# Convolution stage of a four-stage network: rows normalised three images ahead, relu and low parts first in engine order, half of the second kernel's mixing on VectorE

## The diff under test

The rows of image i+3 instead of i+2 are loaded, turned, normalised and squared while image i is convolved; the transposition back and all that follows stay two images ahead. On ScalarE `relu1` moves to the front and `square` behind `copy_n`; on VectorE `split_act` moves ahead of most of `mix1`, and `row_squares` behind `split_n`. Two of the four bank pairs of the second kernel are mixed on VectorE into `part2`, and TensorE adds that with one matmul per half; `mixers` has two matrices instead of four. On TensorE `turn_rows` moves behind `conv1`, and in `conv2` the two insertions come one tap later.

```diff
@@ SyncE
             def sample(i, q, half, first, left):
-                if left > 1:
-                    load_x(i + 2, q)
+                if left > 3:
+                    load_x(i + 4, q)
...
@@ GpSimd
                 at_least(pool, mixed2, n)
-                nc.gpsimd.tensor_tensor(mixers[:, :, :], twin[:, :].unsqueeze(1).to_broadcast([128, experts // 2, 128]),
-                                        mix_pair[:, :].unsqueeze(2).to_broadcast([128, experts // 2, 128]), ALU.mult
+                nc.gpsimd.tensor_tensor(mixers[:, :, :], twin[:, :].unsqueeze(1).to_broadcast([128, 2, 128]),
+                                        mix_pair[:, 2:4].unsqueeze(2).to_broadcast([128, 2, 128]), ALU.mult
                                         ).then_inc(mixers_ready, 1)
             def sample(i, q, half, first, left):
-                if left > 1:
-                    norm(i + 2)
+                if left > 2:
+                    norm(i + 3)
                 add_residual(i, q, half)
                 if left > 1:
                     make_mixers(i + 2)
@@ ScalarE
             def sample(i, q, half, first, left):
-                if left > 1:
-                    copy_rows(i + 2)
-                    square(i + 2)
                 relu1(i)
+                if left > 2:
+                    copy_rows(i + 3)
                 if not first:
                     copy_out(i - 1, 1 - q, half - 1 + q)
                 if left:
                     w2_high(i + 1, 1 - q)
                 if left > 1:
                     copy_n(i + 2, q)
+                if left > 2:
+                    square(i + 3)
                 if left:
                     w1_high(i + 1, 1 - q)
                 relu2(i)
@@ VectorE
+            def mix2(n):
+                dve.wait_ge(pair_ready, n * 2 + 2)
+                at_least(dve, mixed2, n)
+                nc.vector.tensor_scalar(part2[:, :], bank2[:, 0, :], mix_pair[:, 0:1], None, ALU.mult
+                                        ).then_inc(part2_step, 1)
+                dve.wait_ge(part2_step, n * 2 + 1)
+                nc.vector.scalar_tensor_tensor(part2[:, :], bank2[:, 1, :], mix_pair[:, 1:2], part2[:, :],
+                                               ALU.mult, ALU.add).then_inc(part2_step, 1)
             def sample(i, q, half, first, left):
-                if left > 1:
-                    row_sums(i + 2)
                 if left:
-                    mix1(i + 1, (0, 1))
-                if left > 1:
-                    row_squares(i + 2)
+                    mix2(i + 1)
+                    mix1(i + 1, (0,))
+                split_act(i)
+                if left > 2:
+                    row_sums(i + 3)
                 if left:
-                    mix1(i + 1, (2, 3))
-                split_act(i)
-                if left:
+                    mix1(i + 1, (1, 2, 3))
                     w2_low(i + 1, 1 - q)
                 if left > 1:
                     route(i + 2)
                     split_n(i + 2, q)
+                if left > 2:
+                    row_squares(i + 3)
                 if left:
                     w1_low(i + 1, 1 - q)
                 scale2(i, q)
@@ TensorE
                 pe.wait_ge(mixers_ready, n + 1)
+                pe.wait_ge(part2_step, n * 2 + 2)
                 at_least(pe, w1_ready, n)
                 for h in range(2):
-                    for k in range(experts // 2):
-                        last = nc.tensor.matmul(mix_bank[:, h, 0:cols // 2], mixers[:, k, :],
-                                                bank2[:, k, h * (cols // 2):(h + 1) * (cols // 2)],
-                                                start=k == 0, stop=k == experts // 2 - 1)
+                    span = slice(h * (cols // 2), (h + 1) * (cols // 2))
+                    for k in range(2):
+                        nc.tensor.matmul(mix_bank[:, h, 0:cols // 2], mixers[:, k, :], bank2[:, 2 + k, span],
+                                         start=k == 0, stop=False)
+                    last = nc.tensor.matmul(mix_bank[:, h, 0:cols // 2], twin[:, :], part2[:, span], start=False, stop=True)
                 last.then_inc(mixed2, 1)
...
-                convolve(c2_bank, bordered2, w2_hi[q], w2_lo[q], range(2))
+                convolve(c2_bank, bordered2, w2_hi[q], w2_lo[q], range(3))
                 if left > 1:
                     turn_normed(i + 2)
-                convolve(c2_bank, bordered2, w2_hi[q], w2_lo[q], range(2, 5))
+                convolve(c2_bank, bordered2, w2_hi[q], w2_lo[q], range(3, 6))
                 if left:
                     mix1(i + 1)
-                convolve(c2_bank, bordered2, w2_hi[q], w2_lo[q], range(5, taps)).then_inc(c2_done, 1)
+                convolve(c2_bank, bordered2, w2_hi[q], w2_lo[q], range(6, taps)).then_inc(c2_done, 1)
...
             def sample(i, q, half, first, left):
-                if left > 1:
-                    turn_rows(i + 2, q, half + 1)
                 conv1(i, q)
+                if left > 2:
+                    turn_rows(i + 3, 1 - q, half + (1 + q))
                 if not first:
                     turn_out(i - 1)
                 if left:
```

More of the change, by code:

```diff
@@ L26, in over_samples @@
     for i in range(2):
-        body(i, i, 0, i == 0, min(3, samples - 1 - i))
+        body(i, i, 0, i == 0, min(4, samples - 1 - i))
     if samples > 6:
@@ L30, in over_samples @@
             for parity in range(2):
-                body(half * 2 + parity, parity, half, False, 3)
+                body(half * 2 + parity, parity, half, False, 4)
     if samples > 2:
@@ L760, in conv_stage @@
         mix_pair = sb("mix_pair", [128, experts // 2])
-        mixers = sb("mixers", [128, experts // 2, 128])
-        part1 = sb("part1", [128, cols])
+        mixers = sb("mixers", [128, 2, 128])
+        part1, part2 = sb("part1", [128, cols]), sb("part2", [128, cols])
         w1_hi, w1_lo, w2_hi, w2_lo = ([sb(f"w{n}{q}", [128, cols], F16) for q in range(2)] for n in range(4))
@@ L779, in conv_stage @@
         z_ready, router_mm, logits_ready = sem("z_ready"), sem("router_mm"), sem("logits_ready")
-        pair_ready, mixers_ready = sem("pair_ready"), sem("mixers_ready")
+        pair_ready, mixers_ready, part2_step = sem("pair_ready"), sem("mixers_ready"), sem("part2_step")
         part1_step, mixed1, w1_hi_ready, w1_ready = sem("part1_step"), sem("mixed1"), sem("w1_hi_ready"), sem("w1_ready")
@@ L822, in _ @@
             load_half(0, 0)
+            load_x(2, 0)
+            load_x(3, 1)
             over_samples(sp, samples, sample)
@@ L891, in _ @@
                 make_mixers(n)
+            norm(2)
             over_samples(pool, samples, sample)
@@ L926, in sigmoid @@
                 at_least(act, part1_step, n * 4)
+                at_least(act, part2_step, n * 2)
                 of_parity = logits[:, :].rearrange("p (k e) -> p e k", e=2)
@@ L990, in _ @@
                     w1_high(0, 0)
+            copy_rows(2)
+            square(2)
             act.wait_ge(bn_ready, 1)
@@ L1092, in _ @@
                 if n == 0:
+                    mix2(0)
                     mix1(0, range(4))
@@ L1095, in _ @@
                     w1_low(0, 0)
+            row_sums(2)
+            row_squares(2)
             dve.wait_ge(bn_ready, 1)
@@ L1201, in _ @@
                     mix1(0)
+            turn_rows(2, 0, 1)
             over_samples(pe, samples, sample)
```

## What the kernel has to compute

```python
x = x + _L0_conv_ref(_ln_c(x), ...)

def _cond_conv(x, w_bank, r):
    k = jnp.einsum('be,eoihw->boihw', r, w_bank)      # 8 experts, 3x3, 64 -> 64
    ...
r = jax.nn.sigmoid(jnp.mean(x, axis=(2, 3)) @ router_w.T + router_b)
out = jax.nn.relu(_bn(_cond_conv(x, w1, r), g1, b1, m1, v1))
out = _bn(_cond_conv(out, w2, r), g2, b2, m2, v2)
return jax.nn.relu(out + x)
```

## Where the time went without the edit

| | |
|---|---|
| Time, median of 3 runs (lowest, highest) | 4258.0 us (4256.6, 4259.3) |
| The profiled execution's own time | 4260.0 us |
| Span of the profile | 4258.2 us |
| Busy over the span: TensorE, VectorE, ScalarE, GpSimd | 93%, 60%, 54%, 40% |
| Stretch 150 to 550 us (convolution stage): TensorE, VectorE, ScalarE, GpSimd busy | 365.0, 223.5, 191.8, 194.6 us of 400 |
| Granted TensorE clock in that stretch | 1.00 |
| ScalarE for one image there: copy of the turned image L911, two high parts L914, square L904 | 0.60, 1.20, 0.63 us |
| VectorE: row reduction L1005, first mixing step L1031, further ones L1034 | 0.69, 0.61, 0.82 us |
| GpSimd, `norm` after its second wait: L858, L860, L862, L865 | 0.71, 0.78, 1.65, 1.04 us |
| GpSimd: centring L855, residual sum L872, mixers L878 | 1.61, 1.28, 1.04 us |

### One profiled run, no edit

How to read it: one execution, slowest core, us unless ns; L and a number is a source line. 1 busy time by engine, 2 the same in 40 slices (tenths; PEclk the granted TensorE clock), 3 DMA queues, 4 the chain that set the end, 5 groups by cost and what they waited for, 6 DMA issues and landing times. The chain is left out here.

```text
span 4258.2 us, 90705 instructions
## 1 busy us (share of the span) xinstructions
PE 3969.9 (93%) x28896; PEld 1526.1 (36%) x28896; DVE 2553.1 (60%) x4721; ACT 2288.7 (54%) x4045; POOL 1706.8 (40%) x1762
## 2 busy tenths in 40 slices
PE   6999969999999999999999779999699999999999
PEld 3555533333333333333333234444333333333333
DVE  3555547777777777777777546666444444444443
ACT  3444435555555555555555423222277777777776
POOL 3454424343433334333443323333144444444443
PEclk9999989999999999999999889999799999999999
DMA  1111110000000000000000067777300000000000
GB/s 56 45 47 47 44 54 6 11 11 11 11 11 11 11 6 11 11 11 11 11 10 11 30 100 117 118 119 116 76 16 23 22 22 22 22 22 21 17 21 11
DMA packets 171183, 143.63 MB, mean 34 GB/s; under 512 B 117456, under 2 KB 118416, under 8 KB 170320
## 3 DMA queue, kind: packets, MB, share of 16 engines
q1 hardware_dynamic: 166352, 132.93, 14.9%
q10 hardware_dynamic: 4608, 8.39, 0.7%
HBM read 98.57 MB, written 42.68 MB: 33 GB/s over the span
## 5 line engine op out<-in xcount | busy, mean ns | idle before, releaser
L287 POOL TENSOR_TENSOR F_total<-F_total,F_weighted 128x512 f32<-128x512 f32 x640 | 813.0, 1270 | 1665.1 <-DVE F_weighted L505 1105.4
L630 PE MATMUL F_h_bank<-F_xs,F_w_hi 128*128 128x512 f16 x3072 | 1176.9, 383 | 36.3 <-DVE F_hidden L485 35.8
L631 PE MATMUL F_h_bank<-F_xs,F_w_lo 128*128 128x512 f16 x3072 | 1165.7, 379 | 0.0
L641 PE MATMUL F_o_bank<-F_hidden,F_w_out 128*64 128x512 f32 x4096 | 1048.2, 611 | 1.9 <-ACT F_hidden L350 0.9
L485 DVE TENSOR_TENSOR F_hidden<-F_silu,F_h_bank 128x512 f32<-128x512 f32 x1024 | 697.8, 684 | 442.0 <-ACT F_silu L354 426.2
L350 ACT ACTIVATE F_hidden<-F_h_bank,F_b 128x512 f32<-128x512 f32 x1024 | 674.5, 688 | 274.3 <-PE F_h_bank L631 264.9
L354 ACT ACTIVATE F_silu<-F_h_bank 128x512 f32<-128x512 f32 x1024 | 609.9, 597 | 285.7 <-PE F_h_bank L631 285.2
L342 ACT ACTIVATE F_gate_bc<-F_bc_bank 128x512 f32<-128x512 f32 x768 | 457.4, 596 | 468.4 <-PE F_bc_bank L619 446.8
L630 PEld LDWEIGHTS F_h_bank<-F_xs,F_w_hi 128*128 128x128 f16 x3072 | 298.3, 97 | 601.2 <-issue 182.6
L1456 DVE TENSOR_TENSOR C_products<-C_y_bank,C_t 128x512 f32<-128x512 f32 x512 | 318.1, 684 | 226.6 <-PE C_y_bank L1518 226.6
L641 PEld LDWEIGHTS F_o_bank<-F_hidden,F_w_out 128*64 128x64 f32 x4096 | 225.4, 135 | 476.3 <-issue 356.8
(11 more groups left out here) (161 smaller groups left out, 4270.1 us busy)
## 6 DMA issues: line engine op xcount, KB each, us to landing
C_windows<-padded SPq DMA_DIRECT2D x256, 152.0 KB, 5.7
A_x_cm<-in_x SPq DMA_DIRECT2D x64, 128.0 KB, 2.7
A_x_half<-in_x SPq DMA_DIRECT2D x64, 128.0 KB, 2.7
rows<-A_out SPq DMA_DIRECT2D x32, 256.0 KB, 2.0
F_x<-rows SPq DMA_DIRECT2D x32, 256.0 KB, 2.8
rows<-F_y SPq DMA_DIRECT2D x32, 256.0 KB, 2.8
C_x<-rows ACTq DMA_DIRECT2D x32, 256.0 KB, 3.9
padded<-C_part SPq DMA_DIRECT2D x256, 32.0 KB, 2.1
```

Of the source, the lines that this page charges most:

```text
L287: nc.gpsimd.tensor_tensor(total[:, c, :], total[:, c, :], weighted[:, k % 2, :], ALU.add).then_inc(added, 1)
L630: nc.tensor.matmul(dst, w_hi[m][:, w:w + 128], cols, start=True, stop=False)
L631: nc.tensor.matmul(dst, w_lo[m][:, w:w + 128], cols, start=False, stop=True).then_inc(h2_ready if m else h1_ready, 1)
L641: last = nc.tensor.matmul(o_bank[64 * e:64 * e + 64, kk % 2, :], w_out[:, column(u), :], hidden[:, u % ring, :], start=n < 2, stop=n >= up ...
```

## Expected

TensorE was taken to bound the convolution stage: 17.27 - 1.07 - 0.46 - 1.01 = 14.7 us an image, 15.2 expected with the loop; 2.05 saved by 30 images is 62 us, giving 4196 us, range 4178 to 4222.

## Measured

Faster: a run takes 1.7% less time than it did.

The changed kernel took 4183.3 us (median of 4 runs, 4183.1 to 4185.1) against 4257.3 us before (4 runs, 4255.8 to 4259.3). The ratio is 0.9827, 95% interval 0.9810 to 0.9844: 74 us less. The profiled execution took 4185.1 us, with a span of 4183.3 us.

The account below looks back on a forecast made before the run.

Parts of the forecast that it names:

- TensorE sets the pace and idles in two places, 1.07 and 0.46 us an image; both waits go.: Convolution stage: TensorE paces the 17.27 us image; its waits for low parts (1.07 us) and normalised rows (0.46 us) vanish.
- The low parts of the second image end about 1 us before the mixing.: With relu and low parts first on ScalarE and VectorE, they end about 1 us before mixing does, removing TensorE's wait.
- The shorter mixing gives 1.0 us.: TensorE's mixing, 4.05 us an image, falls from 16 to 12 instructions, so 1.0 us goes.
- VectorE has room for two more operations of 0.61 and 0.82 us.: VectorE gains two operations of 0.61 and 0.82 us an image, but is busy only 9.7 of 17.3 us.
- A loop from the turned rows over ScalarE, VectorE, GpSimd and the mixers has 14.7 us and no slack.: Copies and square 2.6, reduction 0.8, GpSimd 4.5, sum 1.3, mixers 0.5, mixing 3.0, convolution 1.4, transposes 0.6: 14.7 us, no slack.
- Contention stretches it by 0.5 us, to 15.2.: GpSimd slows beside VectorE (1.61 us against 1.04 a pass), so the 14.7 us loop is expected to give 15.2 us.
- The residual sum becomes what the output transposes wait for.: The residual sum, 7.05 us idle before it in the old kernel, queues behind GpSimd's norm and holds up TensorE's output transposes.
- The sum adds the terms up.: TensorE's floor for one image in the convolution stage: 17.27 - 1.07 - 0.46 - 1.01 = 14.7 us.
- The way to a slower kernel, 17.5 us an image by contention.: Loop and wait for w1 stretch an image by contention over 17.5 us, some 3 beyond the loop: 4270 us, chance 0.03.

## Review

### Why the prediction was right, and where its terms were off

The prediction was 4196 us in a range of 4178 to 4222, faster with a chance of 0.94; measured are 4183.3. The direction and the main reasons held, the gain was 74 us instead of 62. Of the 12 us more, about 8 lie in the convolution stage (70 us instead of 62); most of the rest lies in the involution stage, of which the prediction said nothing.

The main cause of the outcome is the new order of the work, with rows normalised three images ahead: it takes away both places in which TensorE waited, 1.07 and 0.46 us an image. With the order alone and the mixing left on TensorE the kernel took 4205.2 us, 53 us less than before. Moving half of the mixing to VectorE on top of that brought 22 us more, of which 17.4 lie in the convolution stage; moved by itself, without the new order, it cost 89 us.

The last 4 us or so stay open. They lie in the involution stage, which the change does not touch: in one profile each it took 554.7, 555.4 and 555.9 us in the three kernels without the moved mixing and 550.8 to 552.4 us in the four with it. Its cause was not tested.

- *TensorE sets the pace and idles in two places, 1.07 and 0.46 us an image; both waits go.* Right. With the order alone an image fell from 17.21 to 15.47 us, with no wait of TensorE left. (The 17.27 us that the prediction started from is the longer of two lengths that alternate, 17.27 and 17.15.) That is 1.74 us where the two waits are 1.53; the other 0.21 us is not in the waits as the profile books them. It is spread over the borders of TensorE's groups: the router's matmuls and the row transposes, for one, took 0.81 us before (324.69 to 325.50) and 0.71 in the new order (0.32 and 0.39).
- *The low parts of the second image end about 1 us before the mixing.* Right: in the changed kernel they end at 311.26 us, and TensorE takes up the second convolution at 312.60.
- *The shorter mixing gives 1.0 us.* On TensorE's timeline it gives 0.93, but the image became only 0.67 shorter, since the mixing now waits 0.26 us longer, for its mixers. With 15.47 us an image before this step, TensorE's own work would be about 14.5 us, less than the 14.7 of the prediction.
- *VectorE has room for two more operations of 0.61 and 0.82 us.* It had room, but less than thought: they took 0.65 and 1.71 us, and VectorE was busy for 12.7 of 14.8 us an image, up from 9.7 of 17.2.
- *A loop from the turned rows over ScalarE, VectorE, GpSimd and the mixers has 14.7 us and no slack.* Right as to the loop: a second power step on GpSimd, 1.65 us, made the kernel 41 us slower (1.38 us an image), though GpSimd idles 6.5 us an image. That its 14.7 us lies so near to the 14.78 of one image is in part luck: the four GpSimd steps came out 1.2 us shorter than entered, the sum and the mixers 1.0 us longer. And what delays the reduction in it is not the square but VectorE's low parts of the turned image, which end 0.4 us later than the square.
- *Contention stretches it by 0.5 us, to 15.2.* This is the term that was mis-sized: the image took 14.80 us. The parts moved in opposite directions. The norm's four last steps were entered with 4.5 us and took 3.29, because the two small ones took 0.20 us each instead of 0.71 and 0.78. The residual sum and the mixers were entered with 1.8 us and took 2.8 with their gap (sum 1.49 us, mixers 1.12). The durations were carried over from the old order, but they depend on what VectorE does at the time. That GpSimd slows beside VectorE was read rightly: the centring of 1.61 us takes 1.04 us at the start of the kernel before, where VectorE is idle.
- *The residual sum becomes what the output transposes wait for.* Wrong: it was ready 0.5 us early. The mixers, one step later, were what TensorE waited for.
- *The sum adds the terms up.* Only in the new order do they add up, and there nearly: 1.74 and 0.67 us an image. With the mixing moved and nothing else, the kernel was not some 30 us faster but 89 us slower (4346.8 us): the wait for the low parts grew from 1.07 to 3.1 us, and TensorE's lower clock behind it cost 2.6 us an image. With relu and low parts first and the rows still two images ahead it was 65 us slower (4323.3 us): the wait for the normalised rows grew from 0.46 to 2.64 us.
- *The way to a slower kernel, 17.5 us an image by contention.* It did not come about. The clock, which the prediction did not weigh, was the stronger danger: in the two partial versions just named images behind such a wait took up to 20.6 and 19.9 us, where the waits alone give 17.9 and 18.3.

What sets the 14.80 us now is more than one chain. When the norm's last pass was put behind the mixers, the wait for the mixers went, a wait of 0.18 us for VectorE's low parts of the second kernel and 0.1 us ahead of the first convolution came in its place, and the kernel took 4181.7 us, the same within the interval.

### What to carry to other kernels

Where engines run in fixed order with single buffers, an image can cost the longest loop through them and not the load of the busiest engine: here 1.65 us more on an engine idle 6.5 us cost 1.38 us. So trace the loop around the buffers and add up its steps before adding up gains. A part of a change can be worth the opposite of what it brings in the whole, so cutting work ahead of an unresolved wait can do nothing but lengthen the wait. When a wait of TensorE grows to a few microseconds (2.6 and 3.2 us here), add what the lower clock costs behind it.

### What the runs showed of the hardware

**The clock behind a wait.** With waits of 3.1 to 3.2 us (half of the mixing moved, nothing else) TensorE's granted clock fell to 0.50 (1.2 GHz) behind each of those looked at, from 298, 318 and 338 us on, and eight matmuls took 1.92 us instead of 1.08 behind every wait from 174 us on; behind the first four, up to 155 us, they still took 1.08 to 1.14, though in three of these four the twelve matmuls that follow were slow (2.35 to 2.77 us, and 1.51 in the other). The mean granted clock between 90 and 600 us was 0.85. With waits of 2.6 us (relu and low parts first, nothing else) it fell behind some, mean 0.94; with waits of 1.1 and 0.5 us, as before the change, it stayed at 1.00 from 90 to 550 us. In the first case that cost 2.6 us an image, more than the 2.07 us by which the wait had grown. The Trainium skill, "TensorE: Matmul & The Clock Gate", section "What's actually happening", has the same two levels and says that the clock depends on how busy the array has been recently; by that rule, the trace agrees, with the 0.50 and 1.00 above.

**The same GpSimd step at different times.** (SBUF tensors are those that the kernel allocates with `sbuf_tensor`; PSUM tensors are the banks that its matmuls write.) A 128x8 multiply of the norm took 0.71 us while VectorE ran a mixing step over two SBUF tensors (the kernel before, 315.08 us), 0.20 us while VectorE worked on one tensor in PSUM and one in SBUF (the changed kernel, 303.42 us), and 0.20 us with VectorE idle (the kernel before, 19.12 us). The centring pass took 1.61 us beside mixing steps and 1.04 us with VectorE idle (the kernel before, 40.92 us). The mixers of half the size took 1.12 us in the changed kernel and 0.61 us where the second power step shifted them; the mixers of full size took 1.04. VectorE's mixing step suffers in turn: 0.82 us a step before the change, 1.71 us where it stood beside the residual sum and the mixers. The Trainium skill, "SBUF — State Buffer", section "Who interferes with whom", says that a VectorE instruction with two SBUF inputs contends with a GpSimd instruction that reads SBUF, and that one with at most one SBUF input outside the 2-port modes does not. The 0.71 and 0.20 us above agree with it. The step of 0.71 us and the one of 0.78 behind it ended at 315.79 and 316.64 us, each within 0.1 us of the end of VectorE's mixing step beside it (the two run from 314.91 to 316.58), as if held until then; no run here tells that apart from slower work.
